# Sorted expert rows that carry their token number: each tile scatters its results to the token rows, and plain loads collect them

**Trace summary.** One profiled execution on the slowest core, in us unless ns is written; L12 is line 12 of the kernel. 1 busy time (PEld: TensorE's weight loads), 2 busy tenths in 40 slices (PEclk: granted clock), 3 DMA queues, 4 the chain that ended last, 5 costly groups with the idle time before them and its releaser, 6 DMA issues. The chain is left out here.

```text
span 3692.3 us, 73975 instructions
## 1 busy us (share of the span) xinstructions
PE 3194.7 (87%) x25690; PEld 2524.4 (68%) x25690; DVE 2258.1 (61%) x4197; ACT 2181.3 (59%) x5916; POOL 565.8 (15%) x828
## 2 busy tenths in 40 slices
PE   7999983664885799699999999999899998879998
PEld 5888863552663455488888678888688886467776
DVE  4777761221665354387777677777466665477776
ACT  4777761002463344365555567777677777669997
POOL 2222113014010011100100012222122220010000
PEclk8999995776895899799999999999999999889999
DMA  6000002221320422100000000000000000000000
GB/s 153 9 0 0 0 0 68 77 89 48 97 78 10 115 60 53 29 9 9 18 9 1 6 2 0 0 0 0 1 0 0 0 0 1 1 18 12 12 6 23
DMA packets 121641, 93.32 MB, mean 25 GB/s; under 512 B 43448, under 2 KB 102784, under 8 KB 121472
## 3 DMA queue, kind: packets, MB, share of 16 engines
q1 hardware_dynamic: 116112, 74.75, 7.8%
q0 software_dynamic: 5360, 16.31, 1.4%
HBM read 63.99 MB, written 31.23 MB: 26 GB/s over the span
## 5 line engine op out<-in xcount | busy, mean ns | idle before, releaser
L1653 DVE TENSOR_TENSOR f_h_lo<-f_h,f_h_hi 128x512 fp32r<-128x512 f32 x576 | 409.3, 714 | 112.5 <-ACT f_h_hi L1608 110.6
L1507 PE MATMUL score<-f_x_hi,f_w_hi 128*128 (+1 forms) x832 | 352.1, 423 | 14.2 <-DVE f_x_lo L1626 14.2
L1509 PE MATMUL score<-f_x_lo,f_w_hi 128*128 (+1 forms) x832 | 327.5, 394 | 0.0
L1508 PE MATMUL score<-f_x_hi,f_w_lo 128*128 (+1 forms) x832 | 326.1, 392 | 0.0
L1598 ACT ACTIVATE f_silu<-score 128x512 f32<-128x512 f32 x256 | 153.3, 599 | 221.5 <-PE score L1509 221.5
L748 ACT ACTIVATE work_layer<-work_layer 128x128 f32<-128x128 f32 x512 | 199.1, 396 | 123.2 <-DVE work_layer L694 123.2
L748 ACT ACTIVATE work_attention<-work_attention 128x128 f32<-128x128 f32 x512 | 199.0, 396 | 122.0 <-DVE work_attention L694 122.0
L1075 DVE TENSOR_REDUCE work_layers<-score 128x4 f32<-128x512 f32 x256 | 165.1, 688 | 137.6 <-PE score L989 137.4
L1647 DVE TENSOR_TENSOR f_h<-score,f_silu 128x512 f32<-128x512 f32 x256 | 176.5, 690 | 113.7 <-PE score L1509 111.7
L748 ACT ACTIVATE work_attention<-score,work_attention 128x128 f32<-128x128 f32 x512 | 183.3, 387 | 98.2 <-DVE work_attention L694 98.2
L675 DVE COPY work_attention<-bank 128x512 f32<-128x512 f32 x128 | 88.5, 692 | 234.7 <-PE bank L597 234.7
(11 more groups left out here) (384 smaller groups left out, 8060.6 us busy)
## 6 DMA issues: line engine op xcount, KB each, us to landing
qk_rows<-work_layers SPq DMA_DIRECT2D x16, 512.0 KB, 4.7
work_layers<-qk_rows SPq DMA_DIRECT2D x128, 64.0 KB
o_rows<-work_layers SPq DMA_DIRECT2D x128, 64.0 KB
work_layers<-o_rows SPq DMA_DIRECT2D x32, 256.0 KB, 3.2
raw_experts<-in_L_ffn_We SPq DMA_DIRECT2D x16, 256.0 KB, 2.9
token_rows<-expert_rows SPq DMA_DIRECT2D x23, 128.0 KB, 2.0
work_layers<-token_rows SPq DMA_DIRECT2D x23, 128.0 KB, 4.3
result_rows<-work_layers SPq DMA_DIRECT2D x23, 128.0 KB, 1.9
```

Source lines behind the costliest of these rows:

```text
L1507: pe.matmul(bank, wh[:, at:at + P], hi, start=first, stop=False)
L1508: pe.matmul(bank, wl[:, at:at + P], hi, start=False, stop=False)
L1509: return pe.matmul(bank, wh[:, at:at + P], lo, start=False, stop=last)
L1653: dve.tensor_tensor(slot(hl, j), slot(h, j % NH), slot(hh, j).bitcast(F32), ALU.subtract).then_inc(lo_ready, 1)
```

**Starting point.**

- three runs: 3686.03, 3686.24, 3691.11 us; median 3686.24
- the profiled execution: 3694.03 us, its span 3692.3 us
- mean granted PE clock of the profiled execution: 0.923
- busy of the span: PE 87%, DVE 61%, ACT 59%, POOL 15%
- plan, experts, collect: about 560 to 635, 635 to 845 and 845 to 891 us of the span

**Task.**

```python
def _L0_ffn_ref(x, W1, b1, W2, b2, Wr, br):
    routing_logits = (x @ Wr + br) / TEMPERATURE
    indices = jnp.argmax(jax.nn.softmax(routing_logits, axis=-1), axis=-1)
    out = jnp.zeros_like(x)
    for i in range(num_experts):
        mask = (indices == i).astype(x.dtype)[..., None]
        xi = x * mask
        h = jax.nn.relu(xi @ W1[i] + b1[i])
        out = out + (h @ W2[i] + b2[i])
    return out
...
x = x + jnp.tanh(g_ffn[0]) * _L0_ffn_ref(_layernorm(x, axis=-1), L0_ffn_W1, L0_ffn_b1, L0_ffn_W2, L0_ffn_b2, L0_ffn_Wr, L0_ffn_br)
```

**Modification.** A sorted row gets one more number: 129 instead of 128 floats. The last holds the row to which the tile's result goes. For a token this is its own number (`ids`), which DVE copies into the 129th column of `stage` in 32 small copies, and which then travels with the row through the scatter. Rows of unused slots point to spare rows behind the 4096 token rows of `result_rows` (4096 + slot number): DVE makes these numbers (`spare`), and a DMA on SP writes them as one column to `token_rows` ahead of POOL's scatter.

In the experts stage DVE casts the two number columns of a tile to integers (`home`), and POOL scatters each tile's results in two indirect DMAs (`send`) straight to the token rows. `send(t-3)` stands behind `fetch(t)` in POOL's list. SP keeps the loads of x alone. The rings of weights and of x become 5 deep, the ring of results 3. `first(t)` waits for DVE bank by bank. The base vector's 33 products and their DVE operation move to the end of the plan stage. Collecting is 8 plain loads on SP.

```diff
-            pool.wait_ge(k.sp_zero_in, 16 * nt)
+            pool.wait_ge(spare_in, 16)
+            pool.wait_ge(ids_ready, B)
...
-                                        stage[b // TPG][:, b % TPG * P:(b % TPG + 1) * P], None).then_inc(scattered, 16)
+                                        stage[b // TPG][:, b % TPG * R:(b % TPG + 1) * R], None).then_inc(scattered, 16)
...
+            sp.wait_ge(k.sp_zero_in, 16 * nt)
+            sp.wait_ge(spare_ready, 1)
+            sp.dma_start(k.sp_x_d[:, P:P + 1].rearrange("(n p) o -> p (n o)", n=nt * SH), spare,
+                         allow_slow_non_contiguous=True).then_inc(spare_in, 16)
...
+            pe.wait_ge(rb_ready, 1)
+            pe.wait_ge(rows_out, 16 * (E + 1))
+            for e in range(E):
...
+            step(dve.tensor_scalar(spare, iota[:, 0:nt * SH], float(P), None, ALU.mult))
+            step(dve.tensor_scalar(ids, spare[:, 0:B], part, None, ALU.add))
+            dve.tensor_scalar(spare, spare, part, float(T), ALU.add, ALU.add).then_inc(spare_ready, 1)
+            for b in range(B):
+                dve.tensor_copy(stage[b // TPG][:, b % TPG * R + P:(b % TPG + 1) * R], ids[:, b:b + 1]).then_inc(ids_ready, 1)
...
+            dve.wait_ge(base_done, 1)
+            dve.tensor_scalar(k.sp_base, k.bank[0][:, 0:1], k.gates[:, 4:5], None, ALU.mult)
...
-    NW, NX = 3, 3
+    NW, NX = 5, 5
...
-    y_out = [k.sem(f"{name}_y_out{i}") for i in range(2)]
+    NY = 3
+    y_out = [k.sem(f"{name}_y_out{i}") for i in range(NY)]
...
-            for t in range(nt):
-                fetch(t)
+            def send(t):
+                pool.wait_ge(y_ready, t + 1)
+                pool.wait_ge(home_ready, t + 1)
+                for s in range(SH):
+                    pool.indirect_dma_start(k.sp_y_d[:, :], bass.IndirectOffsetOnAxis(home[t % NX][:, s:s + 1], 0),
+                                            ys[t % NY][:, s * P:(s + 1) * P], None).then_inc(y_out[t % NY], 16)
+            for t in range(nt + 3):
+                if t < nt:
+                    fetch(t)
+                if t >= 3:
+                    send(t - 3)
+            for i in range(NY):
+                pool.wait_ge(y_out[i], 16 * SH * len(range(i, nt, NY)))
...
+                    sp.wait_ge(home_ready, t - NX + 1)
...
-
-            def save(t):
-                sp.wait_ge(y_ready, t + 1)
-                sp.dma_start(rows_of(k.sp_y_d, t), halves(ys[t % 2])).then_inc(y_out[t % 2], 16)
-            for t in range(nt):
-                load(t)
-                if t >= 2:
-                    save(t - 2)
-            save(nt - 2)
-            save(nt - 1)
-            for i in range(2):
-                sp.wait_ge(y_out[i], 16 * len(range(i, nt, 2)))
...
-                if t >= 1:
-                    pe.wait_ge(h_ready, J * t)
...
+                    if t >= 1:
+                        pe.wait_ge(h_ready, J * (t - 1) + j + 1)
...
+                dve.wait_ge(x_in[t % NX], 16 * (t // NX + 1))
+                if t >= NX:
+                    dve.wait_ge(y_out[(t - NX) % NY], 16 * SH * ((t - NX) // NY + 1))
+                dve.tensor_copy(home[t % NX], xs[t % NX].rearrange("p (s r) -> p s r", s=SH)[:, :, P]).then_inc(home_ready, 1)
...
-                if t >= 2:
-                    act.wait_ge(y_out[t % 2], 16 * (t // 2))
-                act.activation(ys[t % 2], Y[t % 2][:, 0:SH * P], ACT.Copy).then_inc(y_ready, 1)
+                if t >= NY:
+                    act.wait_ge(y_out[t % NY], 16 * SH * (t // NY))
+                act.activation(ys[t % NY], Y[t % 2][:, 0:SH * P], ACT.Copy).then_inc(y_ready, 1)
...
-        @block.gpsimd
-        def _(pool):
-            for b in range(B):
-                g, i = b // TPG, b % TPG
-                pool.indirect_dma_start(rows[g][:, i * P:(i + 1) * P], None, k.sp_y_d[:, :],
-                                        bass.IndirectOffsetOnAxis(k.sp_slot[:, b:b + 1], 0)).then_inc(rows_in[g], 16)
+        @block.sync
+        def _(sp):
+            for g in range(G):
+                sp.dma_start(rows[g].rearrange("p (i d) -> p i d", i=TPG),
+                             k.sp_y_d[g * GT:(g + 1) * GT, :].rearrange("(i p) d -> p i d", i=TPG)).then_inc(rows_in[g], 16)
...
-                pe.wait_ge(rows_in[g], 16 * TPG)
+                pe.wait_ge(rows_in[g], 16)
...
-        k.sp_x_d = nc.dram_tensor("token_rows", (sparse_tiles(1) * TS, P), F32).ap()
-        k.sp_y_d = nc.dram_tensor("result_rows", (sparse_tiles(1) * TS, P), F32).ap()
+        k.sp_x_d = nc.dram_tensor("token_rows", (sparse_tiles(1) * TS, P + 1), F32).ap()
+        k.sp_y_d = nc.dram_tensor("result_rows", (T + sparse_tiles(1) * TS, P), F32).ap()
```

More of the change, by code:

```diff
@@ L1738, in plan_sparse @@
     (logits, upper_ready, iota_done, turned, stored_copy, hot_ready, counted, small, places_ready, scattered, rb_ready,
-     rows_out) = (
+     rows_out, base_done, ids_ready, spare_ready, spare_in) = (
         k.sem(f"{name}_{n}") for n in (
             "logits", "upper", "iota", "turned", "copied", "hot", "counted", "small", "places", "scattered", "rb",
-            "rows_out"))
+            "rows_out", "base", "ids", "spare", "spare_in"))
     carve = sparse_layout(k, nt)
-    stage = [carve(GT) for _ in range(G)]
+    R = P + 1
+    stage = [carve(TPG * R) for _ in range(G)]
+    ids, spare = carve(B), carve(nt * SH)
     three = lambda ap: ap.rearrange("p (b e) -> p b e", b=B)
@@ L1788, in _ @@
                 act.wait_ge(turned, g + 1)
-                act.activation(stage[g], k.bank[2 + g % 4], ACT.Copy).then_inc(stored_copy, 1)
+                act.activation(stage[g].rearrange("p (i c) -> p i c", i=TPG)[:, :, 0:P],
+                               k.bank[2 + g % 4].rearrange("p (i c) -> p i c", i=TPG), ACT.Copy).then_inc(stored_copy, 1)
         @block.tensor
@@ L1807, in _ @@
             pe.matmul(k.bank[7][:, 0:B * E], k.mean[:, :], flat(hot), start=True, stop=True).then_inc(counted, 1)
+            pe.wait_ge(rb_ready, 1)
+            pe.wait_ge(rows_out, 16 * (E + 1))
+            for e in range(E):
+                for j in range(J):
+                    at = (e * J + j) * P
+                    pe.matmul(k.bank[0][:, 0:1], k.sp_w2[:, at:at + P], k.sp_relu_b[:, e * J + j:e * J + j + 1],
+                              start=e == 0 and j == 0, stop=False)
+            pe.matmul(k.bank[0][:, 0:1], k.b2_8[:, :], k.ones8[:, :], start=False, stop=True).then_inc(base_done, 1)
         @block.vector
@@ L1869, in experts_sparse, with rows_of, halves @@
 def experts_sparse(nc, k, name, nt):
-    (tr_done, x_ready, h_done, h_ready, y_done, y_ready, c_done, c_ready, bias_ready) = (
-        k.sem(f"{name}_{n}") for n in ("tr", "x_ready", "h_done", "h_ready", "y_done", "y_ready", "c_done", "c_ready", "bias"))
+    (tr_done, x_ready, h_done, h_ready, y_done, y_ready, bias_ready) = (
+        k.sem(f"{name}_{n}") for n in ("tr", "x_ready", "h_done", "h_ready", "y_done", "y_ready", "bias"))
     carve = sparse_layout(k, nt)
-    NW, NX = 3, 3
+    NW, NX = 5, 5
     w_in = [k.sem(f"{name}_w_in{i}") for i in range(NW)]
     x_in = [k.sem(f"{name}_x_in{i}") for i in range(NX)]
-    y_out = [k.sem(f"{name}_y_out{i}") for i in range(2)]
+    NY = 3
+    y_out = [k.sem(f"{name}_y_out{i}") for i in range(NY)]
     W = 2 * J * P + J
     wt = [carve(W) for _ in range(NW)]
-    xs = [carve(SH * P) for _ in range(NX)]
+    R = P + 1
+    xs = [carve(SH * R) for _ in range(NX)]
+    home = [carve(SH).bitcast(I32) for _ in range(NX)]
+    home_ready = k.sem(f"{name}_home")
     xt = [carve(TS) for _ in range(2)]
     ht = [carve(J * TS).rearrange("p (j t) -> p j t", j=J) for _ in range(2)]
-    ys = [carve(SH * P) for _ in range(2)]
+    ys = [carve(SH * P) for _ in range(NY)]
     bias = [carve(2 * J) for _ in range(2)]
-    X, H, Y, C = k.bank[0], k.bank[1:5], k.bank[5:7], k.bank[7]
+    X, H, Y = k.bank[0], k.bank[1:5], k.bank[5:7]
+    def rows_of(dram, t):
+        return dram[t * TS:(t + 1) * TS, :].rearrange("(s p) d -> p s d", s=SH)
+    def halves(tile):
+        return tile.rearrange("p (s d) -> p s d", s=SH)
     with nc.Block() as block:
@@ L1895, in fetch @@
                                         bass.IndirectOffsetOnAxis(k.sp_expert[:, t:t + 1], 0)).then_inc(w_in[t % NW], 16)
[L1896 to L1897 removed]
+            def send(t):
[11 more added lines that the diff above has]
+                pool.wait_ge(y_out[i], 16 * SH * len(range(i, nt, NY)))
         @block.sync
         def _(sp):
[L1901 to L1907, removed]
+            for t in range(nt):
                 if t >= NX:
                     sp.wait_ge(tr_done, t - NX + 1)
+                    sp.wait_ge(home_ready, t - NX + 1)
                 sp.dma_start(halves(xs[t % NX]), rows_of(k.sp_x_d, t)).then_inc(x_in[t % NX], 16)
[L1912 to L1922 removed]
         @block.tensor
@@ L1951, in second @@
                 ins.then_inc(y_done, 1)
-            for e in range(E):
-                for j in range(J):
```

(4 more changed lines are left out.)

6 lines of the change are left out of this document (2 added, 4 removed).

**Forecast.** Stages run one after another; a loop through DMA bounds experts, POOL's 32 gathers bound collect. +1.0 (plan) - 94.1 (experts) - 31.3 (collect) = -124.4 us, so median 3686.24 goes to 3562; forecast 3552 to 3582, range 3548 to 3600.

**Outcome.** Faster: a run takes 3.5% less time than it did.

The changed kernel takes 3557.43 us (median of 4 runs, 3552.01 to 3560.84), the kernel before 3686.14 us beside it (3685.50 to 3691.11). The ratio is 0.9647, with a 95% interval of 0.963 to 0.9663: 128.7 us less, where 124.4 were forecast, and 3557 inside the range of 3548 to 3600. The profiled execution took 3552.01 us, its span 3550.0.

The account below looks back on a forecast made before the run.

Parts of the forecast that it names:

- Plan, +1.0: Plan stage: 32 pipelined DVE copies, 0.075 us each, delay `hot`; 2.0 us covered, so +1.0 us, at most +3.4.
- The column: Plan stage: spare-column write takes 6 to 12 us, hidden; as rival, it delays POOL's scatter, kernel slower, chance 0.03.
- Experts, -94.1: Experts stage: earlier first product and a 4.2 us period bring the collect stage's start from 844.85 to 750.7, -94.1 us.
- the period: Experts stage: PE, POOL and DMA loop all limit near 4.0 us a tile; 4.2 taken for jitter, upper end 4.9.
- the change of stage: Experts stage's end: 5.3 us from the last scatter's start to the next stage, as in the plan stage.
- y(0): Experts stage's start: 11.4 us from first product to end of copy y(0), left as before at the lower clock level.
- my limits of 4.0: Experts stage: PE needs 4.0 us a tile, and the 8.0 us DMA loop over two PE periods also gives 4.0.
- Collect, -31.3: Collect stage: eight plain loads replace 32 gathers, PE sets the pace at 1.12 us a group; 14 us, -31.3 us.
- PE's clock: Rival, experts stage: PE stays at half clock, 7.9 us a tile, 71 us more, 3633; chance 0.10.
- The late fetch: Rival, experts stage: fetches land in 8 us, a period of 5.7, 31 us more, 3593; chance 0.11.
- DVE against POOL: Rival, experts stage: POOL's three DMA instructions each wait out a 0.5 us rectify, 23 us more, 3585; chance 0.04.
- the bound from the bias row: Plan stage: the expert-bias write gives at most 0.07 us a piece, so the column at most 26 us, 10 late.

**Why the prediction was right, and which steps were mis-sized.**

**Plan, +1.0:** +1.07. The copies pipeline (0.063 us each, I took 0.075) and PE's wait appears, 0.60 us. The first scatter comes 31.3 us after the stage's start, before 30.3. That the sum fits to 0.1 is luck: traces of the same plan stage lie 1.0 to 1.2 us apart. The products ended 31.5 us after the stage's start (585.8; my 596 was 35.9 after that of before). The column took 9.8 us of the 6 to 12.

**Experts, -94.1:** -97.3, and four terms differ, not all in one direction; the period, 3.4 us too long, and the change of stage, 3.1 too short, cancel by luck. From the stage's start, forecast and measured:

| term | forecast | measured |
|---|---|---|
| to the first product | 6.6 | 6.2 (636.57) |
| to the end of copy y(0) | 11.4 | 9.1 (645.62) |
| 21 periods, to the end of copy y(21) | 88.2 (4.2) | 84.8 (4.04) |
| to the start of the last send | 4.1 | 4.1 (734.49) |
| to the next stage | 5.3 | 8.4 (742.85) |
| sum | 115.6 | 112.5 |

*y(0)* I took from rows at the lower clock level. PE is at that level in the first tile, as before (2.93 us for six first products); in the second they take 1.53 us, where it was 2.90 before. *The period:* the loop goes over three tiles of PE, not two. The first product of tile t follows y(t-4), which the second product of t-4 ends, and that stands on PE behind the first product of t-3. So the loop closes from the first product of t-3 to that of t: one PE period of 3.73, then 0.38 + 0.3 + 2.54 + 4.4 + 0.1 = 7.7, together 11.45, or 3.82 a tile, not 4.0. PE's bound was 3.73, not 4.0 (I had added up records, and a record ends after the next has begun), and POOL's 3.83, not 3.8. So my limits of 4.0 were 0.2 to 0.3 too high; what came on top in the mean, 4.04 - 3.83 = 0.2, was the margin that I had taken for jitter without a row for it. The kernel with sends five behind shows that this part came from landings: with the fetches further ahead PE's 3.73 is what remains. *The change of stage* was carried over from another stage and was 3.1 us too short; its cause is open.

**Collect, -31.3:** -32.9. The step that had PE as the pace is wrong: ACT is. My row of 1.12 us a group was at a granted clock of 0.50; from 746.9 to 751.6 it is 0.70, and PE needs 4.63 us for six groups, 0.77 each. ACT's eight operations run through in 6.42 us, 0.80 each, waiting only for the first. So the 12.4 us are 4.1 to the first load's landing, 1.2 for the first group on PE, 6.4 on ACT and 0.7 for DVE's last addition, against my 14.

**Rivals.** *PE's clock:* granted 1.00 from 645 to 715, so that rival fell. *The late fetch* is there but small: landings spread to 6.7 us, in the median 4.4. *DVE against POOL:* the fetches take 974 ns instead of 937, the sends 962, the scatters follow each other by 1.27 us as before. With DVE busy 39 of 70 us the trace shows 4% on POOL's instruction and not the 0.5 us each of that rival. By the Trainium skill, page "SBUF — State Buffer", section "Summary: rules for kernel authors", GpSimd's descriptor writing is starved while VectorE is in its 2x or 4x mode; no row here shows VectorE's mode, so the 4% does not speak against that rule. *The column:* the 5888 pieces of 4 bytes took 9.0 to 9.8 us, a third of the bound from the bias row. Between 572 and 576 the DMA engines were busy all the time and moved 6 GB/s:

```profile
572.00:576.00 4.00, 3.40 (x26) 3.05 (x25) 2.61 (x8) 2.13 (x5) 0.00 (x0) 0.97 1.02 6
```

That agrees with the Trainium skill, page "DMA: Bandwidth & Descriptors", section "Specifications", by which pieces under 512 bytes are each read, changed and written back; the trace shows the slowness, not the reading.

**What made the gain**, by the runs: of 128.7 us, the move of the base products made 9 to 11, collecting by plain loads made 33 and gave 16 of it back on POOL in the experts stage. The rest, some 100, is the period, and that is SP's order, no load behind a save that still waits for its y, far more than depth of rings. Before, PE's transposes waited for x in 20 tiles, 63.9 us in all; after, only in the first. A part of the 100 came by PE's clock. The second products of a tile stand in the loop of the kernel before; their windows before and after:

```profile
665.00:825.00 160.00, 56.52 (x288) 54.66 (x288) 0.79 0.30 92
```

```profile
645.00:715.00 70.00, 33.35 (x274) 31.72 (x273) 1.00 0.61 184
```

At 16 products a tile that is 3.14 us a tile at a granted clock of 0.79, while PE waited for x in tile after tile, and 1.95 at 1.00, with those waits gone. So by my estimate up to 22 x 1.2 = 26 of the 100 us; no run takes the clock apart from the order.

**What to carry to other kernels.**

When a queue's loads arrive late although buffers are free, look at what stands ahead of them in the same queue and what that waits for. Deeper rings don't help against that: here they were worth 0.2 to 0.3 us a tile with and without such a wait, and the order 4. Where one engine's list holds both the work that starts a loop and the work that ends it, put the ending part further behind, as buffers allow: here a late landing then no longer came back through the loop, and the period fell from 4.1 to PE's own 3.73. And before a limit is named, measure its pace from start to start of the same instruction: 0.1 us a tile decided here between PE and POOL.

**What was not expected of the hardware.**

Some of DVE's small operations are longer in the experts stage: the cast of two columns takes 0.16 us in the median and up to 0.40 (ns 153/158/396), here the one at 675.53, which lies beside the send of 675.00. That POOL's DMA instruction is the cause is not shown: the cast at 651.33, beside the send of 651.07, takes 0.16.

```profile
675.53 0.40 DVE L2008 CAST work_layers<-work_layers 128x2 int32<-128x2 f32 x1
```

The fill of `token_rows` with zeros lands in 5.4 us in the median with rows of 516 bytes, of which it writes 512, and in 2.0 with rows of 512; it is issued from 55 to 68 us, and the plan stage is the first to need it. And a stage that ends with POOL's indirect DMAs changes to the next in 4.0 to 8.4 us from the last one's start; in the two stages of the changed kernel their last DMAs had landed 2.3 and 2.2 us after it.
